# Values projected by tile and placed by DMA, first loads in halves, and shorter steps between the front stages of a vision layer

## The diff under test

The values are projected by tile of 128 tokens, straight behind the queries and keys of the tile and from the same transposed tokens (two slots in place of the ring). ScalarE copies them into a row of 12 heads of 17 (16 values and a one), and SP moves each row by DMA to its image's place, where attention reads them; there are six such places. The first image and the embedding's weights are loaded in halves, the feed-forward's weights are loaded from step 4 of the loop, and the loads that SP issues ahead of the loop are in another order. Transposing the norm, the projections and the transposing of queries and keys move to steps s - 1, s - 1 and s - 2, an image's scores begin three steps behind its last tile, and the output of the feed-forward moves from four steps behind the projection to seven. The orders inside a step are remade on every engine; the parts left out are those of VectorE, of ScalarE's loop and of SP's and PE's waits that follow from the rest.

```diff
@@ -44,7 +44,10 @@
 BBUF = 4
-XRING = 5 * TOKENS
+VSLOT = 3
+VRING = 6
+VHEAD = DH + 1
+VROW = HEADS * VHEAD
...
-            top.append(max(top[-1] + 1 if top else 0, 2 * (final_tile(b) + 5) + 2))
-        turn.append(top[-1] + 1)
+            top.append(max(top[-1] + 1 if top else 0, 2 * (final_tile(b) + 2) + 2))
+        turn.append(top[-1])
         for g in range(GROUPS):
-            soft.append(max(soft[-1] + 1 if soft else 0, turn[-1] + 1))
+            soft.append(max(soft[-1] + 1 if soft else 0, turn[-1] + 2))
         out.append(soft[-1] + 2)
     return top, turn, soft, out
 
...
-VALUE_AT = [EXP_AT[GROUPS * b] - 2 for b in range(IMGS)]
...
-        steps.append(max(steps[-1] + 1 if steps else 0, (OUT_AT[final_image(i)] + 3) // 2))
+        steps.append(max(steps[-1] + 1 if steps else 0, (OUT_AT[final_image(i)] + 2) // 2))
...
-STEPS = PROJ_AT[-1] + 8
+STEPS = PROJ_AT[-1] + 9
...
-        xT = sb("xT", [DC, 2, XRING + TILE])
+        xT = sb("xT", [DC, 2, 2, TILE])
...
-        vaug = sb("vaug", [TT, 2, 2, HEADS, 32])
+        vt = sb("vt", [128, VSLOT, VROW])
+        vaug = sb("vaug", [TT, VRING, 2, VROW + 32 - VHEAD])
...
-        SUM_STEP = 5
+        SUM_STEP = 7
...
+            def prepare(i):
+                if beyond(i) > TOKENS - PATCHES:
+                    load_margin(i)
+                if i >= BBUF:
+                    load_bias(i)
+                for b in range(1, IMGS - XSLOT):
+                    if final_tile(b) == i - 2:
+                        load(b + XSLOT)
...
+            def place_v(i):
+                sp.wait_ge(v_copied, i + 1)
+                over = (TILE * (i + 1) - 1) // TOKENS - VRING
+                if over >= 0:
+                    sp.wait_ge(pv_ready, GROUPS * (over + 1))
+                for p, half, at, n in token_runs(i):
+                    b = (TILE * i + p) // TOKENS
+                    sp.dma_start(vaug[at:at + n, b % VRING, half, 0:VROW], vt[p:p + n, i % VSLOT, :])\
+                        .then_inc(v_placed[i % VSLOT], 16)
...
-            load(0)
+            first = slice(TOKENS - PATCHES, TOKENS)
+            sp.dma_start(xp[:, 0:KC // 2, first], x_d[0, :, 0:KC // 2, :]).then_inc(x_begun, 16)
+            sp.dma_start(xp[:, KC // 2:KC, first], x_d[0, :, KC // 2:KC, :]).then_inc(x_loaded[0], 16)
+            load(1)
             load_bias(0)
-            load(1)
+            load(2)
             for i in range(1, BBUF):
                 load_bias(i)
-            for i in range(TBUF):
+            load_rope(0)
+            load_rope(1)
+            load(XSLOT)
+            for i in range(2, TBUF):
                 load_rope(i)
-            load(2)
-            for s in range(STEPS):
+            for s in range(-3, STEPS):
                 for i in tile_at(s + 1):
-                    if beyond(i) > TOKENS - PATCHES:
-                        load_margin(i)
-                    if i >= BBUF:
-                        load_bias(i)
-                for b in range(IMGS - XSLOT):
-                    if final_tile(b) == s - 1:
-                        load(b + XSLOT)
-                for i in tile_at(s - 2):
-                    if i >= TBUF:
-                        load_rope(i)
-                for i in at(PROJ_AT, s - 7):
-                    store(i)
+                    next_rope(i)
                 for b in at(NMAX_AT, 2 * s):
                     place_max(b)
+                for i in tile_at(s - 2):
+                    place_v(i)
                 for b in at(NMAX_AT, 2 * s + 1):
                     place_max(b)
+                for i in at(PROJ_AT, s - 8):
+                    store(i)
+                for i in tile_at(s + 3):
+                    prepare(i)
...
+                    if i == 0 and c == KC // 2:
+                        pe.wait_ge(loaded_embed, 16)
+                        pe.wait_ge(x_loaded[0], 16)
...
-            def project_v(b):
-                pe.wait_ge(xT_copied, X_COPIES[final_tile(b)])
-                k = take(("v", b), 1, v_copied, b + 1)
-                place = TOKENS * b % XRING
-                for t in range(2):
-                    for c in range(2):
-                        last = pe.matmul(turn[0:TT, k, t * D:(t + 1) * D], xT[:, c, place + t * TT:place + (t + 1) * TT],
-                                         wqkv[:, c, QK:3 * D], start=(c == 0), stop=(c == 1))
+            def project_v(i):
+                pe.wait_ge(xT_copied, i + 1)
+                k = take(("v", i), 1, v_copied, i + 1)
+                for c in range(2):
+                    last = pe.matmul(turn[:, k, 0:D], xT[:, i % 2, c, :], wqkv[:, c, QK:3 * D],
+                                     start=(c == 0), stop=(c == 1))
                 last.then_inc(v_ready, 1)
...
-                pe.wait_ge(v_copied, b + 1)
+                for i in range(TOKENS * b // TILE, final_tile(b) + 1):
+                    pe.wait_ge(v_placed[i % VSLOT], 16 * runs_loaded(i, VSLOT))
...
-            for s in range(STEPS):
+            for s in range(-3, STEPS):
                 if s == SUM_STEP + 1:
                     weight_sums()
-                for b in at(OUT_AT, 2 * s - 2):
-                    transpose_on(b)
                 for n in at(MAX_AT, 2 * s):
                     max_scores(n)
-                for i in tile_at(s - 3):
-                    transpose_xn(i)
                 for i in tile_at(s):
                     embed(i)
+                for b in at(OUT_AT, 2 * s):
+                    transpose_o(b)
+                for i in at(PROJ_AT, s - 7):
+                    ffn_out(i)
+                for b in at(OUT_AT, 2 * s - 1):
+                    transpose_on(b)
+                for i in tile_at(s - 1):
+                    transpose_xn(i)
+                for n in at(EXP_AT, 2 * s):
+                    exp_scores(n)
+                for i in at(PROJ_AT, s):
+                    project_out(i)
+                for i in tile_at(s - 2):
+                    transpose_qk(i)
                 if s >= TILES + LATE:
                     keep_busy(s)
                 for i in at(PROJ_AT, s - 1):
                     transpose_xr(i)
-                for b in at(OUT_AT, 2 * s):
-                    transpose_o(b)
+                for n in at(MAX_AT, 2 * s + 1):
+                    max_scores(n)
+                for n in at(EXP_AT, 2 * s - 1):
+                    weigh_values(n)
+                for n in at(EXP_AT, 2 * s):
+                    weigh_values(n)
                 for b in at(NMAX_AT, 2 * s):
                     transpose_max(b)
-                for b in at(NMAX_AT, 2 * s + 1):
-                    transpose_max(b)
-                for n in at(EXP_AT, 2 * s):
-                    exp_scores(n)
-                for i in at(PROJ_AT, s):
-                    project_out(i)
-                for i in tile_at(s - 5):
-                    transpose_qk(i)
-                for n in at(EXP_AT, 2 * s - 1):
-                    weigh_values(n)
-                for n in at(MAX_AT, 2 * s + 1):
-                    max_scores(n)
-                for n in at(EXP_AT, 2 * s):
-                    weigh_values(n)
-                for i in at(PROJ_AT, s - 4):
+                for i in at(PROJ_AT, s - 5):
                     transpose_yr(i)
                 for i in at(PROJ_AT, s - 1):
                     ffn_in(i)
-                for b in at(VALUE_AT, 2 * s):
-                    project_v(b)
-                for b in at(VALUE_AT, 2 * s + 1):
-                    project_v(b)
                 for n in at(EXP_AT, 2 * s + 1):
                     exp_scores(n)
-                for i in tile_at(s - 3):
+                for i in tile_at(s - 1):
                     project_qk(i)
-                for b in at(OUT_AT, 2 * s - 1):
-                    transpose_on(b)
+                for i in tile_at(s - 1):
+                    project_v(i)
                 for b in at(OUT_AT, 2 * s + 1):
                     transpose_o(b)
-                for i in at(PROJ_AT, s - 4):
-                    ffn_out(i)
+                for b in at(OUT_AT, 2 * s):
+                    transpose_on(b)
+                for b in at(NMAX_AT, 2 * s + 1):
+                    transpose_max(b)
...
-            def copy_v(b):
-                act.wait_ge(v_ready, b + 1)
-                if b >= 2:
-                    act.wait_ge(pv_ready, 3 * (b - 1))
-                act.activation(vaug[:, b % 2, :, :, 0:DH],
-                               turn[0:TT, bank_of["v", b], 0:2 * D].rearrange("p (t h d) -> p t h d", t=2, d=DH),
-                               ACT.Copy).then_inc(v_copied, 1)
+            def copy_v(i):
+                act.wait_ge(v_ready, i + 1)
+                if i >= VSLOT:
+                    act.wait_ge(v_placed[i % VSLOT], 16 * runs_loaded(i - VSLOT, VSLOT))
+                act.activation(vt[:, i % VSLOT, :].rearrange("p (h d) -> p h d", d=VHEAD)[:, :, 0:DH],
```

(107 more changed lines are left out.)

## What the kernel has to compute

```python
h = concat([cls_tok, cls_token, patches @ W_lin.T + b_lin])   # 64 x 198 x 192, patches of 768
q, k, v = split(layernorm(h) @ w_qkv.T)                       # 12 heads of 16
q, k = rope(q * 16**-0.5), rope(k)
h = h + (softmax(q @ k.T) @ v) @ w_proj.T + b_proj
up, gate = split(bitlinear(layernorm(h), w_in, g_in))         # 512 and 512
h = h + bitlinear(silu(gate) * up, w_out, g_out)
# bitlinear: rmsnorm and gain, rows rounded to 8 bits, weights rounded to -1, 0, 1 times their mean size
```

## Baseline

| | before |
|---|---|
| median of 3 runs | 1381.76 us (1381.58 to 1386.32) |
| profiled execution: its time, its span | 1382.6 us, 1380.8 us |
| TensorE matmul (PE) busy | 1327.5 us, 96% |
| TensorE weight load (PEld) busy | 980.4 us, 71% |
| VectorE (DVE) / ScalarE (ACT) / GpSimd (POOL) busy | 975.0 / 904.8 / 1012.3 us |
| chain that ended last, share of PE | 89% |

### Profiler output for the unedited kernel

The page is one execution under the profiler, slowest core; times in us unless marked ns, Lnnn a source line. Parts: engine busy times, 40 slices in busy tenths (PEclk is TensorE's granted clock), DMA queues, the critical chain, the costliest instruction groups (busy, mean ns, idle before and its releaser), DMA issues.

```text
span 1380.8 us, 37853 instructions
## 1 busy us (share of the span) xinstructions
PE 1327.5 (96%) x13274; PEld 980.4 (71%) x13274; DVE 975.0 (71%) x2318; ACT 904.8 (66%) x1606; POOL 1012.3 (73%) x1610
## 2 busy tenths in 40 slices
PE   3899999999999999999999999999999999999997
PEld 2666777777777777777777777777777777767666
DVE  0644777777777777777787777777777777777765
ACT  0145667676777776767767767767767776767664
POOL 2655777887777787877878877778778778877544
PEclk8899999999999999999999999999999999999999
DMA  5421112221121221222122111211111221100000
GB/s 156 109 51 47 34 50 59 58 55 37 53 62 36 58 53 43 54 67 55 39 60 56 53 41 49 64 53 39 52 49 46 65 58 32 44 12 11 11 15 22
DMA packets 127119, 69.28 MB, mean 50 GB/s; under 512 B 50741, under 2 KB 126358, under 8 KB 126838
## 3 DMA queue, kind: packets, MB, share of 16 engines
q1 hardware_dynamic: 125884, 64.08, 17.7%
q10 hardware_dynamic: 1050, 2.79, 0.7%
HBM read 56.48 MB, written 9.73 MB: 48 GB/s over the span
## 4 chain that ended last, share of the span: by engine, by line
PE 89%; DVE 3%; SPq 2%; DMA 2%; ACT 2%; issue 2%; POOL 1%; DVEq 0%; POOLq 0%; ACTq 0%
PE turn L427 14%; PE score L490 12%; PE turn L513 11%; PE turn L446 10%; PE turn L558 6%; PE turn L501 6%; PE score L469 5%; PE turn L456 4%; PE turn L566 4%; PE turn L539 3%; PE turn L522 3%; PE turn L437 2%; PE turn L540 2%; PE turn L576 2%; PE turn L547 2%
## 5 line engine op out<-in xcount | busy, mean ns | idle before, releaser
L854 DVE TENSOR_REDUCE nmax<-score 99x8 f32<-99x1584 f32 x192 | 346.9, 1807 | 77.4 <-PE score L469 77.3
L675 ACT ACTIVATE prob<-score 99x1584 f32<-99x1584 f32 x192 | 286.6, 1493 | 95.9 <-PE score L490 95.9
L1019 POOL CAST qkTr<-qkT 128x768 fp32r<-128x768 f32 (+15 forms) x114 | 110.2, 973 | 198.5 <-ACT qkT L661 198.5
L427 PE MATMUL turn<-wlin,xp 128*128 128x192 f32 x1188 | 220.1, 337 | 24.9 <-DMA xp<-in_x 17.5
L427 PEld LDWEIGHTS turn<-wlin,xp 128*128 128x128 f32 x1188 | 199.6, 197 | 30.7 <-issue 30.7
L490 PE MATMUL score<-qkT 17*99 17x198 f32 x3072 | 179.2, 347 | 4.6 <-DVE nmax L854 4.5
L513 PE MATMUL turn<-prob,vaug 99*32 99x198 f32 x3072 | 167.4, 337 | 0.0
L446 PE MATMUL turn<-wqkv,xT 96*128 96x384 f32 x396 | 156.5, 519 | 0.0
L490 PEld LDWEIGHTS score<-qkT 17*99 17x99 f32 x3072 | 115.8, 160 | 51.3 <-issue 50.3
L1024 POOL TENSOR_SCALAR ve<-mv 128x1 f32<-128x1 f32 x99 | 123.1, 1243 | 32.8 <-DVE mv L847 24.9
L1033 POOL TENSOR_TENSOR yg<-y,gout 128x512 f32<-128x512 f32 x99 | 125.8, 1271 | 9.7 <-ACT yr L737 8.2
(11 more groups left out here) (98 smaller groups left out, 2694.2 us busy)
## 6 DMA issues: line engine op xcount, KB each, us to landing
xp<-in_x SPq DMA_DIRECT2D x64, 588.0 KB, 4.7
out<-h SPq DMA_DIRECT2D x99, 96.0 KB, 2.0
qkT<-nmaxT SPq DMA_DIRECT2D x192, 3.1 KB
bias<-in_added SPq DMA_DIRECT2D x30, 74.2 KB
win<-in_win ACTq DMA_DIRECT2D x1, 768.0 KB
wlin<-in_wlin ACTq DMA_DIRECT2D x1, 576.0 KB, 3.8
rope<-in_cos SPq DMA_DIRECT2D x30, 6.2 KB
rope<-in_sin SPq DMA_DIRECT2D x30, 6.2 KB
```

The source lines that it names most:

```text
L427: last = pe.matmul(turn[:, k, 0:D], xp[:, c, place:place + TILE], wlin[:, c, :], start=(c == 0), stop=(c == KC - 1))
L675: act.activation(prob[:, :, 4 * g:4 * g + 4, :].rearrange("p t r n -> p r t n"), score[0:TT, :, 0:2 * TOKENS].rearrange("p r (t n) -> p r ...
L854: dve.tensor_reduce(nmax[:, b % 2, :, 4 * g:4 * g + 4].rearrange("p t r -> p r t"), score[0:TT, :, 0:2 * TOKENS].rearrange("p r (t n) -> p ...
L1019: pool.tensor_copy(qkTr[:, :, place:place + n], qkT[:, :, place:place + n]).then_inc(qkT_rounded, 1)
```

## Timing with the edit

The kernel now needs 1.7% less time.

The changed kernel takes 1358.18 us in the median (1357.48 to 1361.1, 4 runs) against 1381.67 us before: 23.5 us less, a ratio of 0.9829 with the interval 0.981 to 0.9849. The forecast was 1350 us with 1331 to 1373. The profiled execution took 1361.1 us, its span is 1359.3 us.

A forecast was written before the change was run, and what follows sets the result against it. It took TensorE to bound the long middle and waits the two ends: 1381.8 - 19 (values) - 4.7 (idle products) - 9 (loads) - 3 (filling and draining) + 4 (new waits) = 1350 us, range 1331 to 1373 us.

The forecast's parts named there:

- TensorE bounds the middle: Between 400 and 1000 us TensorE is busy 598.67 of 600 us, so only products taken from it shorten the time.
- fewer products for the values: Value projections on TensorE: 396 instructions by tile instead of 512 by image, 75 us instead of 93.9; 18 to 20 us less.
- fewer idle products: Schedule falls from 119 to 116 steps, so 24 of TensorE's 152 idle products, 29.6 us together, go: 4.7 us less.
- earlier loads: Kernel start: halved first loads, earlier second image and later feed-forward weights regain 8 to 10 of 17.5 us waited for images.
- a shorter filling and draining: Both ends: four steps less between a tile's embedding and its last product give another 3 us.
- new waits: TensorE's middle: closer stages, more SP transfers per tile and 99 ScalarE value copies instead of 64 add 4 us.
- column price: Queries and keys, same weights: 156.5 / (396 x 384) us per column, so about 0.195 us for 192 value columns.
- its danger: TensorE waits 0.5 us in about 100 steps and late weights stall first gated products: near 1400 us; slower by over 0.5%, 0.07.

## Looking back

### Why the prediction was right in sum and wrong in its parts

The forecast was 1350 us; 1358.2 was measured, inside the range. It said: TensorE bounds the middle, fewer products for the values give 19 us, fewer idle products 4.7, earlier loads 9, a shorter filling and draining 3, new waits cost 4.

**The main cause is the middle, and there the reading was right.** TensorE was busy for 598.7 of 600 us before and for 599.9 after, so time could only leave with its work. Between VectorE's additions of attention's output for the first and the 90th tile (the middle; the filling lies ahead of it, the draining behind it) the kernel went from 1164.6 to 1132.7 us, 31.9 us less, with the clock at 1.00 in both. With the values put back to one projection per image in the changed kernel, that stretch was 1159.4 us: the values by tile are worth 26.7 us of it. Of these, 18.9 us are their products, from each start to the next (80.4 against 61.5 us), and 6.3 us are idle time of TensorE that the values by image bring in this order (9.9 against 3.6 us).

**But that worth depends on TensorE's order, which the forecast left out.** It took the saving from the product's price alone. Put alone into the old order, the same values made the kernel slower (1385.0 against 1380.4 us, ratio 1.005): the outputs' transposes then got the PSUM bank of the embedding just issued and stood for its bias addition, 0.71 us from start to start instead of 0.22. Swapping those transposes with their neighbour brought 1375.5 us. The rest of the change without the values gave 1373.6 us, 0.5% less. The two parts alone multiply to 1.005 x 0.9946 = 1.000, with the swap to 0.992; together they measure 0.983. Over 60 tiles at full clock (21st to 81st) the values alone with the swap took off 7.4 us, the rest alone 2.0, both together 20.0. So some 10.5 of these 20 us come only when both are there. About half of that (5.6 us) is idle time of TensorE, 3.5 and 4.2 us with either part, 1.9 before and 0.2 in the changed kernel; the other half, prices of products that change with their neighbours, was not isolated.

**The price of the values came out right, partly by luck.** The forecast gave 396 instructions 75 us, by columns, and so 18 to 20 us less. Its own column price gives 0.198 us for 192 columns and 78.3 us in all, 15.6 us less; the 75 is a slip. By busy time the row fell from 93.9 to 82.6 us, only 11.3, but busy time counts the end of a group that runs under the next product, and there are more groups now. From each product's start to the next the values fell by 18.9 us in the middle: an instruction costs as much as before (0.171 us, before 0.173), and there are fewer. Prices of other products, for which there was no term, moved both ways over the 60 tiles: those of probabilities and values fell from 94.0 to 87.5 us, now that two groups stand together and not on both sides of a score group, and the transposes of queries and keys from 45.8 to 39.4, while the transposes of rounded rows rose from 14.8 to 21.5, the embedding from 118.5 to 123.1 and the feed-forward's first products from 53.7 to 57.0. For the probabilities the order is the cause and not the new place of the values: it is 94.0 us with the values alone in the old order, and 87.5 with the values by image in the new one. The 4 us of new waits did not come in the middle: TensorE stood still there for 3.6 us, before for 6.1.

**The failed step is the ends: 12 us were forecast off them, 10 us came on.** It expected 9 us from loading the first images earlier and 3 from a shorter filling and draining. The loads did what was read from the waits: the wait for images fell from 17.5 to 7.0 us. But the first residual came only 3.4 us earlier. SP issues everything in one order, three of its issues for the small rotation tables took 3.7, 5.0 and 2.8 us, and the first row maxima behind them left 11 us after their transpose. The late feed-forward weights are behind it, as with the weights loaded early no such issue took over 1.6 us in the first 60 us. How they hold SP is open: the DMA engines' share was 0.99 from 36 to 44 us, but 0.32 and 0.07 during the second and third issue, while SP's own image load, asked for at 38.35 us, landed only at 51.5. TensorE stood for 11.0 us and then ran at half clock until 78 us. The forecast had named SP's order and the late weights as its danger, but as a wait in every step and a stall of the feed-forward; it came once, in the filling, for the row maxima. The same filling took 101.2 us in another kernel's profile, with a wait of 6.1 us, so some 6 us of its length change between executions. Without the values' transfers the wait was 2.7 us and the first residual addition came at 93.8 us. With the maxima issued by ScalarE it was 1.5 us and 97.3 us, but ScalarE then issued them all through the kernel, the middle grew by 28.1 us, 22.2 of it idle time of TensorE, and the kernel took 1381.2 us. With the weights loaded early the wait was 1.3 us and the images' loads were late instead: 1357.3 us, no gain. The Trainium skill (DMA: Bandwidth & Descriptors, "Queues, rings and completion order") says that the queues of SP and ScalarE share the same 16 DMA engines and are not engines of their own; the trace agrees: SP's image asked for at 38.35 us, with ScalarE's weight loads on the way, took 13.1 us to land, and one asked for at 38.86 us in the kernel with the weights loaded early took 5.4 us.

**The draining cost 13.8 us more, and most of it is clock.** From the 90th tile's residual addition to the end the span is 119.0 us at a mean clock of 0.87 against 105.2 at 0.98. TensorE's busy time in it rose from 91.2 to 102.7 us for nearly the same instructions (872 and 878), 11.4 of the 13.8 us; its idle time rose from 14.0 to 16.3. In the new order TensorE stands for 1.2 to 1.7 us at its score groups, with the idle products elsewhere in the step, and half clock follows such waits. With the four idle products of a step moved ahead of the two score groups, and begun one step earlier, that part took 107.9 us at 0.97, with as many idle instructions in it (136), and the kernel 1346.6 us. The waits alone do not account for it: the kernel before waits up to 1.8 us at once in this part, and the one with the moved products stands still for 14.7 us, both near full clock. The forecast counted idle products as work to be saved, 4.7 us for 24 of them; 16 went, their busy time rose from 29.6 to 31.0 us, and what mattered was where they stand. The Trainium skill (TensorE: Matmul & The Clock Gate, "Part 1: The HAM clock gate") says that the throttled state is the default and that activity releases it; the trace agrees, with 16 score instructions in 0.93 us at full clock and 1.66 us at half, behind a wait of 1.70 us.

In sum: 31.9 us gained in the middle and 3.4 in the filling, 13.8 lost in the draining, 21.5 in the profiled executions and 23.5 in the medians. The total was near the forecast by luck in part: a larger middle and poorer ends offset each other.

### What to carry to other kernels

When an engine is busy all the time, price the work that is removed, but then ask what follows it on that engine: with few buffers in rotation, one more user can hand a stage a buffer that is not free, and most of the saving (here 8.7 of 13.3 us over 60 tiles) goes into waits of 0.3 us that no single row makes conspicuous. Read a product's price from its start to the next product's start, as busy time counts the end that runs under the next one. Cut two traces at the same piece of work, not at the same time, and read filling, middle and draining apart, with the granted clock of each. Idle products belong where the engine waits; counting them as work, or placing them by habit, misses both of their prices.

### What was not expected of the hardware

Three DMA issues in a row, of a few KB each, took SP 2.8 to 5.0 us where most take 0.3 to 0.5 us (in the middle now and then 1.5 to 2.5). The DMA engines were 99% busy with other loads through the first of them and at the start of the second; the last ended at 50.6 us, shortly before SP's own image load landed at 51.5. Three small issues on ScalarE cost 1.6 to 1.7 us of its time, and with them in each image's turn the middle grew by 28.1 us. A different order of the same products changes their price on TensorE without any wait shown: 6.5 us of 94.0 over 60 tiles for the products of probabilities and values.
